# A graph network of four layers: edge sort, layer 0's order of work and the layer norm's moments rearranged over the engines

## The diff under test

Sorting: the key is split into a high part of 200 values and a low part of 256, so each one-hot matmul becomes two; the keys' rows come from a DMA that reads one row for all partitions, out of a small table written at the start; the turned one-hots are made by TensorE and copied by ScalarE; row and place buffers are four, not two. The keys are loaded first, and several clears and a weight scaling move from VectorE to GpSimd or behind the sort. Layer 0: GpSimd issues one quarter of a group's gathers after the scatter, two quarters after the second cross product, and the last quarter at the round's end; VectorE takes the feature means before the running maximum and the selectors after the statistics; TensorE's last piece of the second map stands behind the maximum's turn, and ScalarE's copies of that map behind the exponentials. Node stages: the aggregation of the moments, the shift and the mean go from VectorE to GpSimd.

```diff
+JH = NJ // 2
+RB4 = 4
...
-        part_i = tmp("part_i", [P, 5, 2, ET], I32)
+        part_i = tmp("part_i", [P, 2, 2, ET], I32)
...
-        oh_hi = tmp("oh_hi", [P, 2, 2, NJ], BF16)
-        oh_lo = tmp("oh_lo", [P, 2, 2, P], BF16)
+        oh_hi = tmp("oh_hi", [P, 2, 2, JH], BF16)
+        oh_lo = tmp("oh_lo", [P, 2, 2, 2 * P], BF16)
...
-        byte_f = tmp("byte_f", [P, 3, 2, ET])
-        dg = tmp("dg", [P, 2, 3, 2, P], BF16)
-        oht = tmp("oht", [P, 2, 2, P])
-        gj = tmp("gj", [P, 2, NJ])
+        krow = tmp("krow", [ET // 2, 4 * P])
+        KR = tmp("KR", [P, 2, 2, P])
+        oht = tmp("oht", [P, 2, 2, 2, P])
+        gj = tmp("gj", [P, 2, JH])
         gt = tmp("gt", [P, 2, P])
         pos = tmp("pos", [P, 2, 2, 2])
-        pos_i = tmp("pos_i", [P, 2, 2], I32)
-        rowt = tmp("rowt", [P, 2, AW])
+        pos_i = tmp("pos_i", [P, RB4, 2], I32)
+        rowt = tmp("rowt", [P, RB4, AW])
...
         def reached(u, r):
 
-            return F[r][:, 0:NJ] if u else O[:, 2 + r, 0:NJ]
+            return F[r][:, 0:JH] if u else O[:, 2 + r, 0:JH]
+
+        def one_hot(hot_hi, hot_lo, u, r, h):
+
+            return hot_lo[:, u, r, h * P:(h + 1) * P], hot_hi[:, u, r, :]
+
+        def last_tile(i, u):
+            return i + (u - 1) // RB4, (u - 1) % RB4
...
         def prep_sync(sp):
+            sp.dma_start(keys_i[:, :, :], keys_in).then_inc(keys_loaded, 16)
+            sp.dma_start(con[:, :], const_in).then_inc(keys_loaded, 16)
             sp.dma_start(w[:, :], w_in).then_inc(loaded, 16)
-            sp.dma_start(con[:, :], const_in).then_inc(loaded, 16)
             sp.dma_start(XG_w, wscale_in).then_inc(loaded, 16)
...
+            sp.wait_ge(setup_done["dve"], 2)
+            sp.dma_start(key_rows.rearrange("(k i) p -> i k p", k=4), krow[:, :].rearrange("i (k p) -> i k p", k=4)).then_inc(keys_loaded, 16)
+            sp.wait_ge(keys_loaded, 48)
+            rows_of = key_rows.rearrange("(r t) p -> t r p", r=2)
+
+            def load_keys(t, u):
+                sp.dma_start(KR[:, u % 2, :, :], rows_of[bass.ds(t, 1), :, :].broadcast_to([P, 2, P])).then_inc(key_in[u % 2], 16)
+
+            def load_row(i, u, first, last):
 
                 wait(sp, row_out[u], i * 32)
-                sp.dma_start(rowt[:, u, :], attr_in.rearrange("(t p) c -> t p c", p=P)[i * 2 + u]).then_inc(row_in[u], 16)
-            loop(sp, HT, load_row)
-
+                sp.dma_start(rowt[:, u, :], attr_in.rearrange("(t p) c -> t p c", p=P)[i * RB4 + u]).then_inc(row_in[u], 16)
+                if not (isinstance(i, int) and i == T4 - 1 and u >= RB4 - 2):
+                    sp.wait_ge(c_rank, i * RB4 + (u + 1))
+                    load_keys(i * RB4 + (u + 2), u)
             for u in range(2):
-                sp.wait_ge(row_out[u], 32 * HT)
+                load_keys(u, u)
+            loop_tiles(sp, load_row)
...
-            dve.memset(ones_b[:, :], 1.0)
-            dve.memset(M[:, :, :, :], 0.0)
-            dve.memset(G[:, :, :, :], 0.0)
-            dve.memset(MC[:, :, :, :], 0.0)
-            dve.memset(MF[:, :, :], 0.0)
-            dve.memset(MK[:, :, :], 0.0)
-            dve.memset(keys2[:, :, :], -1.0).then_inc(zeroed, 1)
-            dve.wait_ge(loaded, 64)
-
-            dve.tensor_tensor(w[:, :], w[:, :], XG_w, ALU.mult).then_inc(setup_done["dve"], 1)
+            dve.wait_ge(keys_loaded, 32)
...
-                    dve.tensor_scalar(oh_hi[:, u, r, :], iota_b[:, :], hi_f[:, r, bass.ds(t, 1)], None, ALU.is_equal)
-                    ins = dve.tensor_scalar(oh_lo[:, u, r, :], iota_b[:, NJ // 2:NJ // 2 + P], lo_f[:, r, bass.ds(t, 1)], None, ALU.is_equal)
+                    dve.tensor_scalar(oh_hi[:, u, r, :], iota_b[:, JH // 2:JH // 2 + JH], hi_f[:, r, bass.ds(t, 1)], None, ALU.is_equal)
+                    ins = dve.tensor_scalar(oh_lo[:, u, r, :], iota_b[:, JH - P:JH + P], lo_f[:, r, bass.ds(t, 1)], None, ALU.is_equal)
...
             def ranks(i, u):
-                t = i * 2 + u
-                rows = F[2 + u]
-
-                dve.wait_ge(c_row, t + 1)
-
-                wait(dve, c_g, t - 1)
-                dve.tensor_scalar(oht[:, u, :, :].rearrange("p r n -> p (r n)"), rows[:, 2 * P:4 * P], con[:, K_PIDX:K_PIDX + 1], None, ALU.is_equal).then_inc(c_oht, 1)
+                t, w2 = i * RB4 + u, u % 2
+
+                dve.wait_ge(key_in[w2], i * (8 * RB4) + (16 * (u // 2) + 16))
 
                 wait(dve, c_rank, t)
                 wait(dve, c_posi, t - 1)
                 for r in range(2):
-                    ins = dve.scalar_tensor_tensor(gt[:, r, :], rows[:, r * P:(r + 1) * P], key_f[:, r, bass.ds(t, 1)],
-                                                   con[:, K_TRI:K_TRI + P], ALU.is_equal, ALU.mult, accum_out=pos[:, u, r, 0:1])
+                    ins = dve.scalar_tensor_tensor(gt[:, r, :], KR[:, w2, r, :], key_f[:, r, bass.ds(t, 1)],
+                                                   con[:, K_TRI:K_TRI + P], ALU.is_equal, ALU.mult, accum_out=pos[:, w2, r, 0:1])
                 ins.then_inc(c_rank, 1)
 
             def places(i, u):
 
-                t = i * 2 + u
+                t, w2 = i * RB4 + u, u % 2
                 dve.wait_ge(c_g, t + 1)
                 wait(dve, c_pick, t)
                 for r in range(2):
-                    ins = dve.scalar_tensor_tensor(gj[:, r, :], reached(u, r), 1.0, oh_hi[:, u, r, :], ALU.mult, ALU.mult, accum_out=pos[:, u, r, 1:2])
+                    ins = dve.scalar_tensor_tensor(gj[:, r, :], reached(w2, r), 1.0, oh_hi[:, w2, r, :], ALU.mult, ALU.mult, accum_out=pos[:, w2, r, 1:2])
                 ins.then_inc(c_pick, 1)
 
                 wait(dve, row_out[u], i * 32)
                 dve.wait_ge(c_pick, t + 1)
-                dve.tensor_tensor(pos_i[:, u, :], pos[:, u, :, 0], pos[:, u, :, 1], ALU.add).then_inc(c_posi, 1)
+                dve.tensor_tensor(pos_i[:, u, :], pos[:, w2, :, 0], pos[:, w2, :, 1], ALU.add).then_inc(c_posi, 1)
 
             def place(i, u, first, last):
                 ranks(i, u)
                 if not first:
-                    places(i + (u - 1), 1 - u)
+                    places(*last_tile(i, u))
                 if not last:
 
-                    wait(dve, c_upd, i * 2 + u)
-                    one_hots(i * 2 + (u + 1), 1 - u, c_hot2)
+                    wait(dve, c_upd, i * RB4 + u)
+                    one_hots(i * RB4 + (u + 1), 1 - u % 2, c_hot2)
...
-            def key_rows(t, u):
-                pe.wait_ge(c_dg, t + 1)
-                wait(pe, c_rank, t - 1)
-                for k, at in ((0, 0), (1, 0), (2, 2 * P)):
-                    ins = pe.matmul(F[2 + u][:, at:at + 2 * P], ones_b[:, :], dg[:, u, k, :, :].rearrange("p r n -> p (r n)"),
-                                    start=k != 1, stop=k > 0, skip_group_check=True)
-                ins.then_inc(c_row, 1)
-
             def place(i, u, first, last):
-                t = i * 2 + u
+                t, w2 = i * RB4 + u, u % 2
 
                 pe.wait_ge(c_hot2, t + 1)
+                wait(pe, c_oht, t - 1)
+                pe.sem_inc(gate, 1)
+                for r in range(2):
+                    for h in range(2):
+                        lo, _ = one_hot(oh_hi, oh_lo, w2, r, h)
+                        ins = pe.matmul(F[2 + w2][:, (2 * r + h) * P:(2 * r + h + 1) * P], lo, ident_b[:, :], start=True, stop=True, skip_group_check=True)
+                ins.then_inc(c_flip, 1)
                 pe.wait_ge(c_offs, t + 1)
                 for r in range(2):
-                    ins = pe.matmul(O[:, r, 0:NJ], oh_lo[:, u, r, :], oh_hi[:, u, r, :], start=False, stop=False, skip_group_check=True)
+                    for h in range(2):
+                        lo, hi = one_hot(oh_hi, oh_lo, w2, r, h)
+                        ins = pe.matmul(O[:, r, h * JH:(h + 1) * JH], lo, hi, start=False, stop=False, skip_group_check=True)
                 ins.then_inc(c_upd, 1)
-                if not last:
-                    key_rows(t + 1, 1 - u)
                 pe.wait_ge(c_oht, t + 1)
                 wait(pe, c_pick, t - 1)
+                pe.sem_inc(gate, 1)
                 for r in range(2):
-                    ins = pe.matmul(reached(u, r), oht[:, u, r, :], off[:, u, r, :], start=True, stop=True)
+                    for h in range(2):
+                        ins = pe.matmul(reached(w2, r), oht[:, w2, r, h, :], off[:, w2, r, h * JH:(h + 1) * JH], start=h == 0, stop=h == 1)
                 ins.then_inc(c_g, 1)
-            key_rows(0, 0)
             loop_tiles(pe, place)
...
         def prep_scalar(act):
-            def diagonals(t, u):
-
-                wait(act, c_row, t - 1)
+            def offsets(i, u):
+
+                t, w2 = i * RB4 + u, u % 2
+                wait(act, c_upd, t)
+                wait(act, c_g, t - 1)
                 act.sem_inc(gate, 1)
-                for k in range(3):
-                    for r in range(2):
```

(168 more changed lines are left out.)

40 lines of the change are left out of this document (20 added, 20 removed).

## What the kernel has to compute

```python
# layer 0, cut to its core
s_n, v_n = _equiv_layernorm(s, v, gamma_s, beta_s, gamma_v)
msg_s = (s_n @ Ws_src)[src] + (s_n @ Ws_dst)[dst]
msg_v = einsum(v_n, Wv_src)[src] + einsum(v_n, Wv_dst)[dst]
m1_s, m1_v = _cg_tp(msg_s, msg_v, y0, y1, *split(rbf @ W_rbf))
a = sum(leaky((m1_s @ W_alpha).reshape(e, H, AS_)) * alpha_dot, -1)
ex = exp(a - segment_max(a, dst)[dst])
alpha = ex / (segment_sum(ex, dst)[dst] + 1e-16)
val_s, val_v = m1_s @ Ws_val, einsum(m1_v, Wv_val) * sigmoid(...)
h = concat(linear maps of _cg_tp(val_s, val_v, y0, y1, ...))
out = node + linear(segment_sum(alpha * h, dst))
# all four layers
x = _layernorm(x + L0(x, ...)); x = _layernorm(x + L1(x, ...))
x = _layernorm(x + L2(x, ...)); x = _layernorm(x + L3(x, ...))
```

## Baseline

| | |
|---|---|
| time before, median of 3 runs | 6717.21 us (6713.86 to 6730.07) |
| the profiled execution | 6719.2 us, span 6717.3 us |
| busy PE / VectorE / ScalarE / GpSimd | 4889.1 / 4520.8 / 2921.3 / 3541.0 us |

### One profiled run, no edit

How to read it: one execution, slowest core, us unless ns; L and a number is a source line. 1 busy time by engine, 2 the same in 40 slices (tenths; PEclk the granted TensorE clock), 3 DMA queues, 4 the chain that set the end, 5 groups by cost and what they waited for, 6 DMA issues and landing times.

```text
span 6717.3 us, 100163 instructions
## 1 busy us (share of the span) xinstructions
PE 4889.1 (73%) x23476; PEld 3439.2 (51%) x23476; DVE 4520.8 (67%) x14508; ACT 2921.3 (43%) x7452; POOL 3541.0 (53%) x3854
## 2 busy tenths in 40 slices
PE   5666637777777777006999878688887779999776
PEld 1233315555555555003555577655556745555676
DVE  8999947777767776565555589844448954444698
ACT  0678723333333333443333356533336733333476
POOL 0455536666666665445666522367762346666222
PEclk9999968787878888558999977799999989999887
DMA  9311131111111110892222167522228832122586
GB/s 420 123 46 46 47 30 36 34 36 33 35 34 34 35 36 24 270 284 85 55 54 53 47 218 233 192 61 65 63 59 252 276 97 54 52 50 54 164 255 221
DMA packets 581632, 715.82 MB, mean 107 GB/s; under 512 B 242555, under 2 KB 424651, under 8 KB 574895
## 3 DMA queue, kind: packets, MB, share of 16 engines
q1 hardware_dynamic: 482350, 549.74, 26.6%
q0 software_dynamic: 99200, 165.16, 9.1%
HBM read 421.33 MB, written 311.40 MB: 109 GB/s over the span
## 4 chain that ended last, share of the span: by engine, by line
PE 36%; issue 16%; DVE 15%; POOL 13%; DMA 11%; ACT 7%; SPq 2%; DVEq 0%; POOLq 0%; ACTq 0%
PE ps_f L889 15%; PE ps_o L960 5%; PE ps_o L966 4%; DVE sb_BN L1718 4%; PE ps_o L949 4%; PE ps_o L945 4%; DMA by_src<-sb_rowt,sb_pos_i 3%; DMA sb_GN<-agg_dst 3%; POOL sb_XG L770 3%; DMA sb_rowt<-attr_in 3%; POOL sb_XD L774 2%; PE ps_o L954 2%; DVE sb_GN L1692 2%; POOL sb_RS L1669 2%; DVE sb_MV L1723 2%
## 5 line engine op out<-in xcount | busy, mean ns | idle before, releaser
L1639 ACT ACTIVATE sb_XI<-sb_XI,sb_NM,sb_RS 128x160 f32<-128x160 f32 x1600 | 701.4, 509 | 449.4 <-DVE sb_NM L1730 449.3
L1667 POOL TENSOR_SCALAR sb_RS<-sb_MV 128x4 f32<-128x4 f32 x400 | 113.9, 285 | 1118.8 <-DVE sb_MV L1723 1118.8
L1137 ACT COPY sb_M<-ps_o 128x192 f32<-128x192 f32 (+2 forms) x800 | 245.4, 307 | 1014.9 <-PE ps_o L966 1008.6
L960 PEld LDWEIGHTS ps_o<-sb_MSG,sb_SEL 128*128 128x128 f32 x1600 | 325.3, 229 | 554.8 <-issue 554.8
L960 PE MATMUL ps_o<-sb_MSG,sb_SEL 128*128 128x192 f32 (+2 forms) x1600 | 478.9, 387 | 126.6 <-issue 110.2
L1275 DVE TENSOR_TENSOR sb_P<-ps_f,sb_S 128x512 f32<-128x512 f32 x200 | 138.0, 690 | 573.4 <-PE ps_f L889 573.3
L885 PE MATMUL ps_f<-sb_con,sb_XG 128*128 128x128 f32 (+1 forms) x1200 | 158.9, 276 | 456.0 <-DVE sb_XG L1253 456.0
L889 PE MATMUL ps_f<-sb_AT,sb_w 32*128 32x512 f32 (+3 forms) x600 | 339.4, 662 | 206.8 <-ACT sb_AT L1096 133.2
L854 POOL DMA_INDIRECT agg_dst<-sb_M,sb_IDX x400 | 409.0, 1022 | 152.4 <-issue 132.3
L770 POOL DMA_INDIRECT sb_XG<-x_a,sb_A x400 | 407.6, 1019 | 133.1 <-issue 118.0
L1601 PE MATMUL ps_o<-sb_w,sb_NTa 128*128 128x160 f32 (+1 forms) x2400 | 467.1, 351 | 0.5 <-ACT sb_NTz L1627 0.5
(11 more groups left out here) (253 smaller groups left out, 13687.9 us busy)
## 6 DMA issues: line engine op xcount, KB each, us to landing
x_a<-sb_XI SPq DMA_DIRECT2D x200, 328.0 KB, 2.4
sb_XI<-x_a SPq DMA_DIRECT2D x200, 328.0 KB, 3.4
sb_GN<-agg_dst SPq DMA_DIRECT2D x200, 320.0 KB, 4.0
agg_dst<-sb_zeros SPq DMA_DIRECT2D x25, 1536.0 KB
agg_src<-sb_zeros SPq DMA_DIRECT2D x25, 1536.0 KB
sb_GN<-agg_dst SPq DMA_DIRECT2D x100, 384.0 KB, 3.8
sb_GN<-agg_src SPq DMA_DIRECT2D x100, 384.0 KB, 3.8
sb_XI<-x_in SPq DMA_DIRECT2D x100, 328.0 KB, 3.5
```

Source lines behind the costliest of these rows:

```text
L960: pe.matmul(to, SEL[:, u, q, :], MSG[:, u, q, 0:MW[L]], start=True, stop=False, skip_group_check=True)
L1639: ins = act.activation(XI[:, v, q, 0:C], XI[:, v, q, 0:C], ACT.Identity, scale=RS[:, b, q:q + 1], bias=NM[:, b, q:q + 1])
```

## Timing with the edit

New time over old: 0.968, so faster.

The kernel is faster: 6500.62 us (median of 4 runs, 6484.55 to 6513.85) against 6715.53 us before in the same comparison, a ratio of 0.968 with a 95% interval of 0.965 to 0.971. That is 215 us less, where 358 us were forecast. The profiled execution after took 6513.85 us, its span 6511.2 us.

A forecast was written before the change was run, and what follows sets the result against it. VectorE was taken to bound placing and the node stages after layers 1 and 3, DMA the other node stages, no engine layer 0's edges. Savings of 138 + 150 + 70 = 358 us gave 6360 us, range 6220 to 6530 us.

The forecast's parts named there:

- the sort's term: Placing the sorted edges: VectorE-bound at 3.29 us a tile, then 2.6 us with GpSimd's scatters close behind; 138 us saved.
- Layer 0's edge stage, forecast 150 us: No engine full; moving three quarters of the gathers into GpSimd's wait saves 3 us x 50 groups = 150 us.
- Node stages, forecast 70 us: After layers 1 and 3 VectorE is full; GpSimd takes the aggregation, saving 35 us each; DMA-bound others gain little.
- Setup, forecast 10 us at most: Setup is mostly hidden behind clearing the tables, with DMA full for 200 us; saves 10 us at most.
- The way to slower: GpSimd's small dependent operations pace nodes at 4.5 us, two DMA-bound stages lose 100 us each, about 6800 us; slower 0.04.

## Looking back

### Why the prediction was right on the sort's time and too high on layer 0

**Cause of the gain.** The main cause is the placing pass of the sort: with the old sort put back alone the kernel's ratio to the one before rose from 0.968 to 0.989, 145 us, and the pass took 654.4 us again in place of 519.0 us. The rest is 38 us by layer 0's order (measured by taking it back alone) and, by the traces, 43.7 + 16.0 us in the node stages after layers 1 and 3, less 4.2 + 6.0 us in the two others. The figures by runs are differences of ratios and uncertain by some 23 to 28 us each, so that they needn't add up to 215 us exactly. The kernel took 6500.62 us where 6360 us, with 6220 to 6530 us as the range, were forecast. It came in near the range's slow end because the sort's term held, while layer 0 gave an eighth to a quarter of its term.

**Sort, forecast 138 us: the size right (135.6 us by the traces), half of the reason wrong.** The forecast was 2.6 us a tile, from GpSimd's two scatters of 0.98 and 0.96 us with their issue. 154 tiles took 400 us, 2.60 us each, and GpSimd's scatters and issue fill the whole of it. VectorE lost the comparison with the key digits (0.479 us) and 0.2 us on each half-wide pick. The key rows by broadcast came in time. What the change can't go below is now GpSimd's scatters.

Wrong was the step that the old pass is bound by VectorE because VectorE is 0.9 busy in it. The chain of waits of the kernel before runs through the row buffers there (start, us, what):

```profile
499.07 2.24 DMA by_src<-sb_rowt,sb_pos_i
...
501.48 1.88 DMA sb_rowt<-attr_in
...
504.25 0.29 POOL by_dst L698
...
505.51 2.23 DMA by_src<-sb_rowt,sb_pos_i
```

A row buffer is loaded, waits for GpSimd's two scatters, and is free again when the second one has landed. One turn takes 505.51 - 499.07 = 6.44 us, and with two buffers that is 3.22 us a tile, or 644 us for the 200 tiles of a pass of 654.6 us. From 300 to 800 us the second scatter's landing holds 34.2% of the chain and the row load 28.2%, VectorE little more than 1%. The change has four row buffers, and that broke the ring: GpSimd's wait for a loaded row fell from 120.2 us in those 500 us to 0.9 us in 400 us. VectorE was close behind, with 595.17 us of work in the pass. From these rows I estimate that less work on VectorE alone would have gained some 10 us and four buffers alone at most 60 us, so that it took both; no run takes them apart. The 138 us came out right because the new pace, GpSimd's, was read rightly, and it doesn't depend on what held the old pass. That is in part luck.

**Layer 0's edge stage, forecast 150 us: measured 18 us by the traces, 38 us by the runs.** The forecast said that three quarters of the gathers fit into GpSimd's wait, that the last gather lands earlier, and that this frees about 4 us of a group's 34 us, of which 3 us were counted. The first half held: VectorE's wait for the gathers fell from 207.4 to 71.6 us in about 41 groups, 3.3 us a group. The step that failed is the next one, that what VectorE saves there reaches the group's end. The forecast looked for an idle place on GpSimd and asked neither whether the first gather's indices would be there, nor who waits for the work behind it. The indices come with a group's edge rows, whose load stands in the DMA issue queue behind a link load that waits for VectorE's running maximum. GpSimd stood 138.9 us in 42 groups, 3.3 us a group, at that wait, and the cross product behind it came up to 3.2 us late to VectorE. With the rows' load issued ahead of the links the stage took 1688.6 us, and with the cross product put ahead of the gathers 1660.8 us, against 1742.4 us: 54 and 82 us by the traces, 44 and 64 us by the runs. The better of them gains 100 us on the order before by the traces and 102 us by the runs, so two thirds of the forecast were in the idea, and between three and four fifths of those were lost to the order of two neighbours.

The remaining third is not accounted for by a run of its own. The trace shows two things that the forecast had left out. One is a new wait of 51 us in 42 groups for the copy of the turned maxima. The other is that VectorE's own work got longer, from 1227.78 to 1271.82 us of busy time in the stage, and to 1323.89 us with the rows loaded sooner and 1286.56 us with the cross product first. In the changed kernel 33 of these 44 us are one sum of two SBUF tiles: in 20 of its 50 executions it took 1.48 to 2.47 us in place of 0.56 us. All 20 met GpSimd's cross product and ended 0.43 us after it, and none of the 30 others met it; in the order before, none of the 50 met it. How much of this reached the stage's end is not shown.

**Clock.** Layer 0's chain also runs through TensorE, whose granted clock switches there between 1.2 and 2.4 GHz (0.5 and 1.0 of full speed in the rows); the first output products of a group take 1.57 us at the higher level and 2.93 us at the lower. The changed kernel's profiled execution had the long form in 35 of 50 groups and the kernel before in 14, but three other kernels, two with the new order (one small operation left out; the old sort) and one with the old order, had it in 20 or 21, while their stages still differed (1733.0 and 1726.6 us new, 1757.4 us old). So the new order is worth 24 to 31 us where the clock is alike, and the changed kernel's own profiled stage, 1742.4 us with the long form in some 15 groups more, is 9 to 16 us longer than these two. That execution was also the slowest of the changed kernel's four (6513.85 us, the median 6500.62 us), which fits that the traces show smaller gains over the old order and larger gains of the two reorderings than the runs do. It is not the cause of the missing 110 to 130 us.

**Node stages, forecast 70 us: 49.5 us by the traces (43.7 + 16.0, less 4.2 + 6.0), from a picture half wrong.** Right was that VectorE gives up some 0.5 us a group after layer 1: the group went from 4.54 to 4.05 us. Wrong were two steps. The seven small operations that GpSimd takes over were put at 0.2 us each, beside its power operation of 1.0 us; the one that scales the variance took 653 ns on average there, and GpSimd's chain grew to the whole 4.05 us. After layer 3, where 35 us were expected, 16 us came; GpSimd waited for VectorE in only 13.3 of 336 us there, and one operation less on it brought 12 us more, so it holds part of that stage, and the rest of the shortfall is open. And the node stage after layer 0 was called bound by DMA because its DMA engines were 0.9 busy. It was not: with a single small operation of GpSimd left out it fell from 372.4 to 308.7 us and moved 326 GB/s in place of 270. The stretch of the chain of waits of the kernel before shows what held it (start, us, what):

```profile
2859.13 1.02 POOL sb_RS L1669
...
2860.17 0.05 DVE sb_NM L1730
...
2860.27 1.02 DVE sb_BN L1718 x4
...
2861.42 0.39 DVE sb_MV L1723 x4
...
2862.00 0.56 POOL sb_RS L1667
...
2862.64 1.02 POOL sb_RS L1669
```

One turn of power, shift, statistics, aggregation and scaling is 2862.64 - 2859.13 = 3.51 us, with no DMA in it. The change broke this ring, and GpSimd alone then took as long: the chain of waits of the kernel after in the same stage goes through it from one power (L1726) to the next in 3.65 and 3.47 us.

```profile
2699.14 1.04 POOL sb_RS L1726
...
2700.87 0.87 POOL sb_SQ L1716
...
2702.79 1.04 POOL sb_RS L1726
...
2706.26 1.04 POOL sb_RS L1726
```

**Setup, forecast 10 us at most: nothing, 220.2 us against 217.6 us.** The DMA engines, which clear the tables, are 0.94 busy over it in both kernels; that the clearing covers the rest, as the forecast said, was not tested.

**The way to slower.** It named GpSimd's dependent operations as a pacer of 4.5 us a group in the node stages. That mechanism is real, at 3.5 us after layer 0, and it is why that stage, counted at zero, gained nothing (+4.2 us). After layer 2 (+6.0 us) one operation less brought 7 us, so that there it is at most a part. The key rows came late for only 6.3 us in 154 tiles.

### What to carry to other kernels

Before work is moved into an engine's idle place, ask what that work itself waits for (its indices, through their own queue) and who waits for what stands behind it; of two neighbours the one that nobody waits for goes last. A busy share of 0.9 is no proof that an engine sets the pace, neither of the DMA engines (after layer 0) nor of VectorE (in the placing pass): look in the chain of waits for a ring, of engines or of buffers, whose turn is as long as the stage's period. Handing small dependent operations to an idle engine helps only until their sum, with waits, reaches the period.

### What the runs showed of the hardware

In layer 0's node stage a small operation of GpSimd is held until the VectorE instruction that it meets has ended. The timeline of the kernel after in layer 0's node stage:

```profile
2700.82 0.83 DVE L1760 SCALAR_TENSOR_TENSOR sb_XI<-sb_XI,sb_GN 128x640 f32<-128x640 f32 x1 [2.05 <-DMA sb_GN<-agg_dst]
2700.87 0.87 POOL L1716 TENSOR_SCALAR sb_SQ<-sb_DF 128x4 f32<-128x4 f32 x1
...
2704.51 0.23 POOL L1716 TENSOR_SCALAR sb_SQ<-sb_DF 128x4 f32<-128x4 f32 x1
...
2704.88 0.82 DVE L1760 SCALAR_TENSOR_TENSOR sb_XI<-sb_XI,sb_GN 128x640 f32<-128x640 f32 x1 [2.19 <-DMA sb_GN<-agg_dst]
2705.10 0.67 POOL L1720 TENSOR_TENSOR sb_RS<-sb_SQ,sb_MV 128x4 f32<-128x4 f32 x1
```

The scaling of 128x4 elements takes 0.23 us by itself and 0.87 us when it starts 0.05 us behind VectorE's residual, whose two inputs both lie in SBUF; both end within 0.09 us of each other. In the next group the residual comes later and another operation (L1720) is held in its place, 0.67 us. So by estimate, from the 0.67 and 0.87 us against 0.20 and 0.23 us, about 0.5 us of GpSimd's 3.5 us a group is this hold. The Trainium skill, "SBUF — State Buffer", section "Who interferes with whom", says that a VectorE instruction with two SBUF inputs contends with a GpSimd instruction that reads SBUF, and that the later of the two blocks; this trace agrees, 0.87 against 0.23 us. The hold goes the other way too: in layer 0's edge stage VectorE's sum of two SBUF tiles took up to 2.47 us in place of 0.56 us while GpSimd's cross product ran. In 18 of these 20 meetings the sum's recorded start lay before the cross product's, by up to 0.40 us, and the sum was the one that was held: by the recorded starts, it isn't always the later one.

In the kernel with one operation less the DMA of layer 0's node stage moved 326 GB/s on average over the whole stage, where both other kernels had 270 and 273 GB/s at a busy share of 0.88 and 0.89. With the one operation less the share was 0.99, so 0.88 said little about what was left.
